# Routing table summed by TensorE instead of scattered, and values 17 columns wide in the second attention

**Profile.** One profiled execution on the slowest core, in us unless ns is written; L12 is line 12 of the kernel. 1 busy time (PEld: TensorE's weight loads), 2 busy tenths in 40 slices (PEclk: granted clock), 3 DMA queues, 4 the chain that ended last, 5 costly groups with the idle time before them and its releaser, 6 DMA issues. The chain is left out here.

```text
span 6230.3 us, 130514 instructions
## 1 busy us (share of the span) xinstructions
PE 5595.4 (90%) x49152; PEld 3883.2 (62%) x49152; DVE 4544.8 (73%) x7725; ACT 3522.8 (57%) x5185; POOL 1598.4 (26%) x2157
## 2 busy tenths in 40 slices
PE   7888756799997969999999999999999996699998
PEld 5666556699996744444444445444544545689998
DVE  6888656456555658888888888888888874555554
ACT  5666522233333437777777777777777773233332
POOL 5666524333330000111111111111111113533332
PEclk9999955899998979999999999999999996599999
DMA  1111199222226961111111111111111114422221
GB/s 48 47 47 47 51 150 159 88 85 84 95 68 221 352 224 48 58 61 61 62 61 62 61 61 61 61 61 61 61 61 62 61 47 76 61 87 99 82 83 61
DMA packets 434097, 527.85 MB, mean 85 GB/s; under 512 B 52214, under 2 KB 351892, under 8 KB 433712
## 3 DMA queue, kind: packets, MB, share of 16 engines
q1 hardware_dynamic: 400944, 457.71, 26.2%
q0 software_dynamic: 32768, 64.84, 3.4%
HBM read 337.81 MB, written 185.07 MB: 84 GB/s over the span
## 5 line engine op out<-in xcount | busy, mean ns | idle before, releaser
L1642 DVE TENSOR_REDUCE at_best<-at_psM 128x2 f32<-128x1024 f32 x2048 | 2410.7, 1220 | 366.7 <-PE at_psM L1685 366.2
L1598 ACT ACTIVATE at_p<-at_psE 128x1024 f32<-128x1024 f32 (+1 forms) x2688 | 2067.4, 819 | 600.7 <-PE at_psE L1701 567.3
L1701 PE MATMUL at_psE<-at_q,at_k 50*128 50x512 f32 x4096 | 1124.5, 428 | 84.9 <-ACT at_p L1598 83.3
L1685 PE MATMUL at_psM<-at_k,at_q 48*128 48x512 f32 x4096 | 1096.8, 454 | 52.2 <-DMA at_v<-scratch_v 31.3
L1711 PE MATMUL at_psO<-at_p,at_v 128*32 128x256 f32 x16384 | 1098.5, 386 | 0.0
L1701 PEld LDWEIGHTS at_psE<-at_q,at_k 50*128 50x128 f32 x4096 | 560.2, 185 | 482.8 <-ACT at_p L1598 225.7
L1020 ACT ACTIVATE e_h_hi<-e_psH 128x512 fp32r<-128x512 f32 x512 | 305.8, 597 | 913.1 <-PE e_psH L90 913.1
L1095 DVE SCALAR_TENSOR_TENSOR e_h_lo<-e_psH,e_h_hi 128x512 fp32r<-128x512 f32 x512 | 354.4, 692 | 589.2 <-ACT e_h_hi L1020 589.2
L1711 PEld LDWEIGHTS at_psO<-at_p,at_v 128*32 128x32 f32 x16384 | 428.0, 109 | 533.3 <-issue 311.0
L1685 PEld LDWEIGHTS at_psM<-at_k,at_q 48*128 48x128 f32 x4096 | 493.0, 187 | 361.4 <-DVE at_best L1642 172.1
L90 PE MATMUL e_psE<-e_w_hi,e_h_hi 128*128 128x256 f32 x2048 | 582.4, 284 | 0.0
(11 more groups left out here) (185 smaller groups left out, 8715.8 us busy)
## 6 DMA issues: line engine op xcount, KB each, us to landing
e_w_raw<-in_w SPq DMA_DIRECT2D x64, 1024.0 KB
scratch_qk<-cp_qkh SPq DMA_DIRECT2D x64, 512.0 KB
scratch_qk<-cp_qkl SPq DMA_DIRECT2D x64, 512.0 KB
scratch_v<-cp_va SPq DMA_DIRECT2D x32, 1024.0 KB
at_q<-scratch_qk SPq DMA_DIRECT2D x256, 128.0 KB
at_k<-scratch_qk SPq DMA_DIRECT2D x256, 128.0 KB
at_v<-scratch_v SPq DMA_DIRECT2D x128, 256.0 KB
a_x<-in_x SPq DMA_DIRECT2D x32, 512.0 KB
```

The lines of the kernel that those rows point to most:

```text
L1598: nc.scalar.activation(P[:, u:u + n, :], src, ACT.Exp, scale=HD ** -0.5).then_inc(p_ready, 1)
L1642: nc.vector.reduce_max(best[j % 2][:, h, :, qt], psM[h][:], AX_X).then_inc(m_taken, 1)
L1685: last = nc.tensor.matmul(psM[h][:, a, :], Q[j][r, 128 * qt:128 * qt + 128], K[j][r, 512 * h:512 * h + 512], start=True, stop=True)
L1701: last = nc.tensor.matmul(psE[:, u - u0 if n == 2 else 2, :], K[j][r, 128 * kc:128 * kc + 128], Q[j][r, 512 * half:512 * half + 512], star ...
```

**Old kernel.**

| what | measured |
|---|---|
| busy, PE / DVE / ACT / POOL | 5595.4 / 4544.8 / 3522.8 / 1598.4 us |
| from 1100 to 1120 us, PE / DVE / POOL busy | 0.00 / 0.00 / 11.43 us |
| DMA packets | 434097, 527.85 MB |
| of these, software queue (scatters and gathers) | 32768, 64.84 MB |
| first routing, mean of one DVE operation on 128x128 | 275 to 292 ns |
| first routing, mean of one DVE operation on 128x8 | 143 to 232 ns |

**Reference program.**

```python
x = x + window_attention(layernorm(x))     # 16 heads of 16, windows of 32 tokens
x = x + ffn(layernorm(x))
x = x + attention(layernorm(x))            # 16 heads of 16 over all 1024 tokens
x = x + ffn(layernorm(x))

def ffn(x):                                # S = 16384 tokens, E = 16, C = S / E = 1024
    gate = softmax(x @ Wg)
    idx = argmax(gate, axis=1)
    onehot = one_hot(idx, E)
    loc = sum((cumsum(onehot, axis=0) - 1) * onehot, axis=1)   # place within the expert
    dispatched[idx, loc] = x               # where loc < C
    expert_out = relu(dispatched @ w1) @ w2
    return expert_out[idx, loc] * gate[idx] * (loc < C)
```

**Change tried.** Routing no longer scatters. VectorE writes, for each token, a one-hot row of 128 places and a code of eight columns; GpSimd multiplies the one-hot expert with the code, for the token's number and for its gate; TensorE adds the products of all groups in one PSUM bank, from which index and gate are copied to SBUF. The experts read them there. The 44 place products of a group become nine wider ones. Normalising moves to ScalarE, the inverse deviation to GpSimd (a power, no square root), statistics run four groups ahead, and the loops over groups are unrolled. The window attention's output is kept in two halves of 128 features, so that a partition reads 16 tokens in one piece; x1 is kept in another order of tokens, so that a partition holds eight neighbours. The values are stored and multiplied 17 columns wide instead of 32. The diff, cut:

```diff
-    ag = att.rearrange("(g t p) d -> g p t d", t=4, p=128)
+    ag = att.rearrange("b a (u t p) m -> u a b p t m", u=2, t=4, p=128)
...
                 sp.wait_ge(o_used, 4 * g + 4)
-                sp.dma_start(row(ag, g), AT[s][:]).then_inc(att_stored[s], 16)
+                for a in range(2):
...
-        attg = att.rearrange("(g A c) (a m) -> g a A c m", A=64, c=16, a=2)
-        xog = x_out.rearrange("(g t p) d -> g p t d", t=TI, p=128)
+        attg = att.rearrange("b a (A c) m -> b a A (c m)", c=16)
...
-            pool.wait_ge(table_clear, 16)
-
-            def group(g, s, i):
-                pool.wait_ge(targets_ready, g + 1)
-                T.settle(pool)
-                for t in range(TI):
-                    nc.gpsimd.indirect_dma_start(table, bass.IndirectOffsetOnAxis(ap=target_row[s][:, t:t + 1], axis=0),
-                                                 entry[s][:, t, :], None, bounds_check=E * C - 1,
-                                                 oob_is_err=False).then_inc(scattered[s], 16)
...
+            def entries(g):
+
+                s = g % 2
+                pool.wait_ge(codes_ready, g + 1)
+                after(pool, table_done, g - 1)
+                for v in range(2):
+                    nc.gpsimd.tensor_tensor(entry[s][:, :, v], onehot[s][:].unsqueeze(3).broadcast_to([128, TI, E, CE]),
+                                            what[s][:, v].unsqueeze(2).broadcast_to([128, TI, E, CE]), ALU.mult).then_inc(entry_ready, 1)
+
...
+            def normalise(q):
+                act.wait_ge(shift_ready, q + 1)
+                after(act, xT_done, q - 1)
+                for t in range(TI):
+                    last = nc.scalar.activation(XN[q % 2][:, t, :], XO[q % 3][:, t, :], ACT.Identity,
+                                                bias=shift[q % 2][:, t:t + 1], scale=rstd[q % 2][:, t:t + 1])
+                last.then_inc(xn_ready, 1)
...
-            def normalise(g, s, i, t):
-                if t == 0:
-                    dve.wait_ge(rstd_ready, g + 1)
-                    after(dve, xT_done, g - 1)
-                last = nc.vector.tensor_scalar(XN[s][:, t, :], XO[s][:, t, :], mv[:, t, 0:1], rstd[:, t:t + 1], ALU.subtract, ALU.mult)
-                if t == TI - 1:
-                    last.then_inc(xn_ready, 1)
...
+            def encode(g):
+
+                s = g % 2
+                wide = lambda v: v.unsqueeze(2).broadcast_to([128, TI, CE])
                 dve.wait_ge(exp_ready, g + 1)
                 nc.vector.reduce_sum(total[:], expd[:], AX_X).then_inc(total_ready, 1)
-
+                dve.wait_ge(total_ready, g + 1)
+                nc.vector.reciprocal(share[:], total[:]).then_inc(share_ready, 1)
                 dve.wait_ge(places_done, g + 1)
-                seq.did(nc.vector.tensor_tensor(picked[:], psC[s][:], onehot[s][:], ALU.mult))
-                dve.wait_ge(total_ready, g + 1)
-                after(dve, scattered[s], 16 * TI * i)
-                nc.vector.reciprocal(entry[s][:, :, 1].bitcast(F32), total[:])
-                nc.vector.tensor_copy(entry[s][:, :, 0], R.tokens[:, bass.ds(g * TI, TI)])
+                seq.did(nc.vector.tensor_tensor(picked[:], psC[:], onehot[s][:], ALU.mult))
                 seq.wait(g)
                 seq.did(nc.vector.reduce_sum(place[:], picked[:], AX_X))
-                if ahead:
-                    inverse_deviation(g + 2)
                 seq.wait(g)
-                nc.vector.tensor_scalar(inside[:], place[:], float(C), None, ALU.is_lt)
-                seq.did(nc.vector.tensor_tensor(spot[:], first[:], place[:], ALU.add))
-                tiles(normalise, 0, 1)
+
+                seq.did(nc.vector.tensor_scalar(rounded[:], place[:], -63.5, ROUND, ALU.add, ALU.add))
                 seq.wait(g)
-                seq.did(nc.vector.tensor_scalar(target[:], inside[:], -NONE, NONE, ALU.mult, ALU.add))
-                tiles(normalise, 2, 3)
+                seq.did(nc.vector.tensor_scalar(column[:], rounded[:], ROUND, None, ALU.subtract))
                 seq.wait(g)
-                nc.vector.tensor_tensor(target_row[s][:], target[:], spot[:], ALU.add).then_inc(targets_ready, 1)
-                tiles(normalise, 4, 5, 6, 7)
-                seq.check()
-            groups(dve, NG, group)
+                nc.vector.tensor_tensor(in_column[:], columns[:].unsqueeze(1).broadcast_to([128, TI, CE]), wide(column[:]), ALU.is_equal)
+                seq.did(nc.vector.tensor_tensor(place_row[:], place[:], column[:], ALU.subtract))
+                dve.wait_ge(share_ready, g + 1)
+                seq.wait(g)
+                nc.vector.tensor_tensor(what[s][:, 0], in_column[:], wide(tokens[:, TI * g:TI * g + TI]), ALU.mult)
+                nc.vector.tensor_tensor(what[s][:, 1], in_column[:], wide(share[:]), ALU.mult).then_inc(codes_ready, 1)
+                after(dve, table_done, g - 1)
+                nc.vector.tensor_tensor(in_row[s][:], rows[:].unsqueeze(1).broadcast_to([128, TI, 128]),
+                                        place_row[:].unsqueeze(2).broadcast_to([128, TI, 128]), ALU.is_equal).then_inc(in_row_ready, 1)
+
...
                 last.then_inc(logits_done, 1)
 
-            def places(g, s):
+            def places(g):
 
                 pe.wait_ge(onehot_ready, g + 1)
-                after(pe, targets_ready, g - 1)
+                after(pe, codes_ready, g)
+                nc.tensor.matmul(psC[:], earlier[:], onehot[g % 2][:], start=True, stop=False, skip_group_check=True)
+                for t in range(TI - 1):
+                    nc.tensor.matmul(psC[:, t + 1:, :], ones[:], onehot[g % 2][:, t:t + 1, :].broadcast_to([128, TI - 1 - t, E]),
+                                     start=False, stop=False, skip_group_check=True)
+                nc.tensor.matmul(psC[:], ones[:], counted[g % 2][:].unsqueeze(1).broadcast_to([128, TI, E]),
+                                 start=False, stop=True, skip_group_check=True).then_inc(places_done, 1)
+
+            def fill_table(g):
+
+                pe.wait_ge(in_row_ready, g + 1)
+                pe.wait_ge(entry_ready, 2 * g + 2)
                 for t in range(TI):
-                    nc.tensor.matmul(psC[s][:, t, :], earlier[:], onehot[s][:, t, :], start=True, stop=False)
-                    for before in range(t):
-                        nc.tensor.matmul(psC[s][:, t, :], ones[:], onehot[s][:, before, :], start=False, stop=False)
-                    last = nc.tensor.matmul(psC[s][:, t, :], ones[:], counted[s][:], start=False, stop=True)
-                last.then_inc(places_done, 1)
-            transposes(0, 0)
-            logits(0, 0)
-
-            def group(g, s, i):
-                if next_is_there(g):
-                    transposes(g + 1, 1 - s)
-                places(g, s)
-                if next_is_there(g):
-                    logits(g + 1, 1 - s)
-            groups(pe, NG, group)
-
-
-def expert_stage(nc, T, R, stage, x, table, w1, w2):
+                    last = nc.tensor.matmul(psTable[:], in_row[g % 2][:, t, :], entry[g % 2][:, t],
+                                            start=g == 0 and t == 0, stop=g == NG - 1 and t == TI - 1, skip_group_check=True)
+                last.then_inc(table_done, 1)
+
...
-        slots = sb("slots", [128, NG, TI, 2], U32)
...
-            sp.dma_start(slots[:], table.rearrange("(g p t) o -> p g t o", t=TI, p=128)).then_inc(table_loaded, 16)
...
-                nc.vector.tensor_copy(index[q][:], slots[:, bass.ds(g, 1), :, 0].rearrange("p o t -> p (o t)"))
-                nc.vector.tensor_copy(gate[q][:], slots[:, bass.ds(g, 1), :, 1].rearrange("p o t -> p (o t)").bitcast(F32)).then_inc(index_ready, 1)
+                nc.vector.tensor_copy(index[q][:], R.index[:, bass.ds(g * TI, TI)])
+                nc.vector.tensor_copy(gate[q][:], R.gate[:, bass.ds(g * TI, TI)]).then_inc(index_ready, 1)
...
-    xg_ = x.rearrange("(g t p) d -> g p t d", t=4, p=128)
+    xg_ = x.rearrange("(b p u t) d -> u b p t d", u=2, p=128, t=4)
     qkb = qk.rearrange("r (b h) d n -> b r (h d) n", h=H)
-    vb = v.rearrange("(b h) p k w -> b p h k w", h=H)
+    vb = v.rearrange("b p s h k w -> s b p h k w")
...
-        VA = [sb(f"va{s}", [128, H, 4, 32], F32) for s in range(2)]
+        VA = [sb(f"va{s}", [128, H, 4, HD + 1], F32) for s in range(2)]
...
-    xb = x.rearrange("(b q c p) d -> b c q p d", q=4, c=2, p=128)
+    xb = x.rearrange("(b p q c) d -> b c q p d", q=4, c=2, p=128)
...
     qkp = qk.rearrange("r (u x) d n -> u x r d n", x=2)
-    vp = v.rearrange("(u x) p k w -> u p x k w", x=2)
...
-        V = [sb(f"v{j}", [128, 2, KC, 32], F32) for j in range(4)]
+        V = [sb(f"v{j}", [128, 2, 2, KC // 2, HD + 1], F32) for j in range(4)]
...
+            nc.vector.memset(psO[:], 0.0).then_inc(values_clear, 1)
...
-                        last = nc.tensor.matmul(psO[32 * q:32 * q + 32, 256 * a:256 * a + 256], V[j][:, a, kc, :],
```

(139 more changed lines are left out.)

164 lines of the change are left out of this document (65 added, 99 removed).

**After the run.** Faster: a run takes 3.6% less time than it did.

The changed kernel takes 6064.18 us (6057.65 to 6069.6, four runs), against 6293.84 us for the kernel before (6283.96 to 6301.86): a ratio of 0.964, 95% interval 0.9622 to 0.9658, or 230 us less. The profiled execution after took 6057.65 us, with a span of 6056.0. The profiled execution of before (6231.95 us) was 52 us shorter than the shortest timed one, so the two profiles alone show 174 us of the 230.

The account below looks back on a forecast made before the run. Transfers were taken to bound first routing and projection, PE the second routing; afterwards PE bounds the projection. 6286 - 95 - 35 - 10 - 25 = 6121 us, range 6040 to 6215.

Parts of the forecast that it names:

- 95 + 35 + 10 us: Routings: 95 us saved in the first, 35 in the second, 10 over both from no scatter waits or table read-back.
- 25 in the projection: Projection of the second attention: all bytes shrink by some 14%, PE then bounds instead of the DMA engines, 25 us saved.
- The step that missed: First routing: VectorE waits 78.1 us for 512 B pieces; long pieces and dropped 8 B scatters stop transfers bounding.
- a term of 10 us: Both routings together: no waiting for scatters and no reading of the table back, 10 us more saved.
- 14.5 us a group: First routing: pace taken for each of 16 groups, plus filling and draining, about 260 us for the stage.
- VectorE's sum: First routing: 8 x (417 + 420) ns plus an estimated 6 us of small operations, about 13 us a group.
- 4.3 forecast: Table products on PE in the routings: eight fp32 products, 4.3 us a group alone at full clock, 8.6 at half.
- The strongest way to slower: PE at half clock, second routing 55 us longer; 17-row attention outputs, another 55: about 6360 us; chance of slower 0.05.
- The other half of that way: Attention: 17-row outputs cost 5% more per product, another 55 us.
- the term that the prediction put at nothing: Attention: 17-column weights leave the moving columns alone, 0 us saved.

**Why the prediction was right, and where steps of it missed.**

The prediction was 6121 us, with a range of 6040 to 6215, as 95 + 35 + 10 us saved in the two routings, 25 in the projection and none in the attention. The time is 6064 us. The total held, but in part by luck: the change also contains what really cost the time, which the prediction put in second place.

**The main cause is that the scatters are gone.** The kernel before with its 256 scatters and the waits for them left out (the tokens then go to the experts in a fixed order), and nothing else improved, ran in 6071.94 us against 6339.65, a ratio of 0.9575. Beside the same runs, the changed kernel with only the window attention's output put back to short pieces ran in 6069.8 us, a ratio of 0.9582; the change in its own runs gives 0.964. Without scatters and without a table the routings took 242.9 and 208.7 us, those of the kernels with scatters that write 353 to 398 and 270 to 342. The parts add up: 268 us for the scatters and 41 for the narrower values (6339.65 less 6298.87, with these alone), less 36 for the new table, make 273, and the changed kernel with short pieces saved 270.

**The step that missed: why the DMA engines were full in the first routing.** The prediction laid it first to attention values that arrive in pieces of 512 B, since VectorE waited 78.1 us for them, and named the scatters only beside them, with a term of 10 us for their tail and the reading of the table. With long pieces put into the kernel before, the ratio was 1.0008 and the first routing took 385.2 us; with short pieces put back into the changed kernel it took 269.3 us against 264.9. Without the scatters the same short pieces moved 229 to 243 GB/s at a full DMA share, against 109 to 168 GB/s with them. A packet of the loads and stores took 85 ns on average in the first routing with scatters that write and 51 ns without scatters. It took 53 ns where the same scatters had every entry pointed past the table's end, so that nothing was written (that kernel's ratio was 0.9806, 122 us less). So the writes slow the other packets, while the scatters' own packets took 1.6% of the DMA engines' time. The wait stood where the slowed data was needed, not at what slowed it. A page of the Trainium skill, "DMA: Bandwidth & Descriptors" (Specifications), says that transfers want at least 512 B for full rate and are read, modified and written below that. The runs agree that small writes are dear, with 122 us for 32,768 entries of 8 B, and that pieces of just 512 B are not, with at most some 4 us; none shows the reading and modifying itself.

**Why more came than forecast.** The profiled execution of before had short routings, 623 us together, and the forecast of savings was made from them: 140 us, and between the two profiles 135.5 were found. The timed runs of before were longer than that execution by 52 to 70 us, and the forecast took the savings of the short execution off the longer time. That accounts for most of the 57 us between forecast and result. The routings of the three other profiled kernels with scatters that write took 687 to 733 us together, those of the changed kernel and of the same with short pieces 488 and 490, so the timed runs of before probably lost their time in the routings; no trace of them shows it.

**What bounds the routings now.** The forecast took 14.5 us a group in the first routing and some 13.75 in the second. By the starts of the row maximum, VectorE's first operation on a group, the groups follow each other every 13.80 us and, by the median, 11.02 us. The first is VectorE's (49.07 of 50 us busy), the second TensorE's (50 of 50). The stages still took what was forecast, 264.9 against 260 and 222.9 against 220 us, the second by luck: the forecast had 16 groups of 13.75 us and nothing for filling and draining, whereas 16 x 11.02 is 176 us, and 47 us lie at the two ends. VectorE's sum, about 13 us a group, came near 13.80 by luck too. It left out that the additions of the attention values would take 786 ns instead of 417 (850 to 988 us), 3.0 us a group; and it added whole durations, whereas neighbouring operations overlap at their ends, so that they sum to 15.5 us a group. The table products cost 3.6 to 4.4 us a group in mid-stage, against 4.3 forecast. The strongest way to slower had TensorE stay at half clock, and it did not: the granted clock was 0.73 to 0.83 in mid-stage, against 0.50 to 0.60 before and 0.50 to 0.63 in the kernel that only lacks the scatters. Which part of the new work raised it was not tried. The other half of that way, dearer products with 17 rows of output, did not come either: one took 383 ns against 386.

**What the new table costs.** Against the kernel before without scatters, which makes no table at all, the changed one needs 22.0 us more in the first routing and 14.2 in the second. Part of that is VectorE, which slows where it meets GpSimd's products. Addition of attention values, 830 to 960 us, in the changed kernel and then in the kernel without scatters:

```profile
L757 DVE TENSOR_TENSOR r_xo<-r_x,r_att 128x256 f32<-128x256 f32 x75 | 63.0, 840 | 0.0
```

```profile
L715 DVE TENSOR_TENSOR r_xo<-r_x,r_att 128x256 f32<-128x256 f32 x80 | 33.4, 417 | 0.0
```

840 ns against 417, so 3.4 us more in a group of eight. Of the stage's 128 additions the 22 that met one of GpSimd's entry products took 2.02 us each, the other 106 took 0.41. The same is seen in the second routing's timeline (start, us, what):

```profile
5148.64 4.77 POOL L709 TENSOR_TENSOR r_entry<-r_onehot,r_what 128x1024 f32<-128x1024 bf16 x2 [0.74 <-DVE r_what L833]
...
5149.93 0.29 DVE L789 TENSOR_TENSOR r_below<-r_psL,r_mx 128x128 f32<-128x128 f32 x1
...
5150.47 1.16 DVE L792 SCALAR_TENSOR_TENSOR r_marks<-r_below,r_rank 128x128 f32<-128x128 f32 x1
...
5151.88 0.26 DVE L797 TENSOR_REDUCE r_best<-r_marks 128x8 f32<-128x128 f32 x1
...
5152.40 1.15 DVE L801 TENSOR_TENSOR r_onehot<-r_marks,r_best 128x128 bf16<-128x128 f32 x1
```

While GpSimd's entry products run, the two operations with both inputs in SBUF take 1.16 and 1.15 us, which take 0.27 to 0.28 elsewhere; those that read PSUM (r_below, 0.29) or have one input (r_best, 0.26) keep their time. The two products end at 5151.47 and 5153.41 us, the two operations 0.16 and 0.14 us after them. The Trainium skill's page "SBUF — State Buffer" (the section on its two sides) says that a VectorE instruction with two SBUF inputs contends with a GpSimd instruction that reads SBUF. The trace agrees.

**Projection and attention.** The projection was forecast as bounded by transfers and then by TensorE, 25 us saved; it saved 31.5, and 29.9 with the values alone narrowed. TensorE went from 91% busy to 99.6%. The attention was forecast unchanged and fell by 8.9 us of 2888; the busy time of the products with the values moved from 1098.5 to 1087.2 us. Three quarters of the stage took 2115.7 to 2116.2 us in the three kernels with 17 columns and 2123.1 to 2124.7 in the five with 32, so the term that the prediction put at nothing is some 8 us.

**What stays open** is how the scatters reach the engines. They hold up transfers, as the times of the packets show. They also hold up engines whose data is there: with the attention's output in long pieces and the scatters as before, VectorE stood for 14 us with its input ready, and TensorE idled up to 1.2 us between products even where the scatters write nothing. Whether the issue of the scatters or their packets do this was not tried apart. The Trainium skill's page "Runtime: NRT & Kernel Launch" (Instruction fetch mechanics) says that an engine's instructions come through a DMA queue, and that a taken branch out of the buffered pages costs a fetch. The gaps would fit instructions that come late, but the runs speak against it. Writing the loops out changed nothing (ratio 0.9991). The queues that the profile calls "instruction" had no packet from 5326.90 to 5535.50 us, around the gap of VectorE from 5354.56 to 5371.49, and 7 packets in the 130 us in which TensorE had 30 gaps.

**What to carry to other kernels.**

Many tiny scattered writes cost far more than the engine that issues them shows: here 32,768 entries of 8 B cost 268 us, although GpSimd's 251 us with them lay beside other work and set the end alone only in the last 20 us of a stage. Where a DMA engine share is near one at few GB/s, ask which queue sends the small packets before the pieces of the load that is waited for are made longer. Their own share of the time doesn't give them away (1.6% here), but the mean time of the other queue's packets does (85 against 51 ns). A table that is a permutation can be summed by TensorE from one-hot products for some 4 us of its time per 1,024 entries, if GpSimd's share of the work is kept away from VectorE operations with two SBUF inputs.

**What the runs showed that was not expected.**

- Scatters whose entries all lie past the end of the table, so that nothing is written, still cost about 146 us of the 268, and still send as many packets (8,192 in the two routings).
- Kernels with the same scatters spread widely: profiled first routings took 353, 385, 390 and 398 us, second ones 270, 297, 335 and 342.
- GpSimd's power of 8 elements a partition took 1.67 us, and its products of 1,024 elements 1.9 to 2.8 us each.
- Weights 17 columns wide load in less time than 32 (377.8 against 428.0 us of busy load time for 16,384), but the products over them only went from 1098.5 to 1087.2 us.
